# A last sample's end merged into the image stage, and group statistics taken as sums

**Profiler page.** How to read it: one execution, slowest core, us unless ns; L and a number is a source line. 1 busy time by engine, 2 the same in 40 slices (tenths; PEclk the granted TensorE clock), 3 DMA queues, 4 the chain that set the end, 5 groups by cost and what they waited for, 6 DMA issues and landing times. The chain is left out here.

```text
span 5958.0 us, 56171 instructions
## 1 busy us (share of the span) xinstructions
PE 5216.5 (88%) x11680; PEld 2146.1 (36%) x11680; DVE 5365.7 (90%) x4895; ACT 3178.3 (53%) x3625; POOL 5405.1 (91%) x2340
## 2 busy tenths in 40 slices
PE   6889998888998989889888888999888899987588
PEld 2333333333333333333333333333333333333232
DVE  4899999999999999999999999999999999999584
ACT  3555555555555555555555555555555555555341
POOL 4999999999999999999999999999999999999500
PEclk8999999999999999999999999999999999999797
DMA  4554444445444444544545445454544544455126
GB/s 111 121 127 101 119 115 120 108 109 133 105 116 109 120 121 103 126 120 100 122 120 120 106 111 132 102 118 110 120 116 104 130 114 106 113 124 122 40 62 170
DMA packets 288927, 677.30 MB, mean 114 GB/s; under 512 B 126453, under 2 KB 126869, under 8 KB 286325
## 3 DMA queue, kind: packets, MB, share of 16 engines
q1 hardware_dynamic: 285108, 665.29, 45.7%
q10 hardware_dynamic: 3520, 9.44, 0.5%
HBM read 575.86 MB, written 48.23 MB: 105 GB/s over the span
## 5 line engine op out<-in xcount | busy, mean ns | idle before, releaser
L733 POOL TENSOR_TENSOR state<-du,bt 128x1024 f32<-128x1024 f32 x1536 | 3591.2, 2359 | 55.5 <-PE ypsum L476 54.4
L476 PE MATMUL ypsum<-state,ident 128*128 128x512 f32 x6144 | 2984.6, 625 | 287.4 <-POOL state L741 179.3
L690 ACT ACTIVATE decay<-delta,aneg 128x1024 f32<-128x1024 f32 x1536 | 1704.6, 1113 | 1366.2 <-DVE state L964 1018.7
L958 DVE TENSOR_TENSOR_SCAN decay<-decay,state 128x1024 f32<-128x1024 f32 x832 | 1901.1, 2285 | 72.1 <-ACT decay L690 54.0
L476 PEld LDWEIGHTS ypsum<-state,ident 128*128 128x128 f32 x6144 | 1199.1, 200 | 1827.4 <-issue 1461.1
L741 POOL TENSOR_TENSOR state<-state,ct 128x1024 f32<-128x1024 f32 x704 | 1659.7, 2358 | 48.7 <-DVE state L958 48.5
L958 DVE TENSOR_TENSOR_SCAN state<-decay,state 128x1024 f32<-128x1024 f32 x704 | 1604.3, 2279 | 19.2 <-ACT decay L690 18.9
L964 DVE TENSOR_TENSOR state<-decay,ct 128x1024 f32<-128x1024 f32 x832 | 1015.2, 1220 | 65.5 <-DMA ct<-bc_d 4.8
L364 PE MATMUL mp<-xpad,r 96*96 96x512 f32 x1152 | 534.0, 596 | 2.5 <-DVE x L923 0.9
L364 PE MATMUL ma<-yn,selj 128*96 128x512 f32 x768 | 341.8, 595 | 3.2 <-ACT yn L631 2.1
L471 PE MATMUL ypsum<-yn,ident 128*128 128x512 f32 x384 | 236.6, 748 | 105.2 <-ACT yn L631 103.8
(11 more groups left out here) (174 smaller groups left out, 3614.0 us busy)
## 6 DMA issues: line engine op xcount, KB each, us to landing
bt<-bc_d SPq DMA_DIRECT2D x2048, 128.0 KB, 2.9
ct<-bc_d SPq DMA_DIRECT2D x2048, 128.0 KB, 4.4
du<-r SPq DMA_DIRECT2D x192, 128.0 KB, 2.4
bc_d<-r SPq DMA_DIRECT2D x64, 256.0 KB, 3.0
xin<-in_x SPq DMA_DIRECT2D x33, 384.0 KB, 3.9
du<-xrev SPq DMA_DIRECT2D x96, 128.0 KB, 2.4
du<-xwrap SPq DMA_DIRECT2D x96, 128.0 KB, 2.4
x3d<-x SPq DMA_DIRECT2D x32, 384.0 KB, 3.9
```

The costliest lines, as they stand in the source:

```text
L476: last = nc.tensor.matmul(ypsum[:, HALF * h:HALF * (h + 1)], ident[:, :], state[u % STATE_RING][:, HALF * h:HALF * (h + 1)], start=(m == 0 ...
L690: nc.scalar.activation(decay[u % DECAY_RING][:, :], delta[:, j, :], ACT.Exp, scale=aneg[:, j, n:n + 1]).then_inc(exp_done, 1)
L733: nc.gpsimd.tensor_tensor(state[u % STATE_RING][:, :], du[:, j, :], bt[m][:, :], ALU.mult).then_inc(dbu_done, 1)
L958: V.tensor_tensor_scan(h if pool_weighs(u) else d, d, h, 0.0, ALU.mult, ALU.add).then_inc(scan_done, 1)
```

**Old kernel.**

- time, median of 3 runs: 5951.45 us (5950.42 to 5951.89)
- the profiled execution: 5959.83 us, its span 5958.0 us
- PE, busy share of the span: 5216.5 us (88%)
- DVE: 5365.7 us (90%)
- ACT: 3178.3 us (53%)
- POOL: 5405.1 us (91%)
- POOL, forming inputs (line 733): 1536 instructions of 2359 ns
- POOL, weighing (line 741): 704 instructions of 2358 ns
- POOL, du times delta (line 746): 96 instructions of 2358 ns

**Reference program.**

```python
# x: 32 samples, 96 channels, 32 x 32
x = x + conv3x3_with_weights_mixed_from_8_experts(gn(x))   # routing = sigmoid(mean(gn(x)) @ w + b)
x = x + selective_scan(gn(x))   # 4 directions, 16 states, L = 1024:
                                # delta = softplus(dts @ w + bias); h = exp(delta*A)*h + delta*u*B; y = sum(h*C)
x = x + gelu(batchnorm(conv1x1(concat(gn(x), max_of_shifts_minus(gn(x))))))
x = x + conv2(spectral(conv1(gn(x))))   # fractional and ordinary 2-D transforms of 24 channels,
                                        # magnitude and phase filtered, transformed back
# gn(v): 32 groups of 3 channels; (v - mean) / sqrt(var + 1e-5) over group and image
```

**Patch.**

`tail` goes: the first block ends with the last unit's sum. The last sample's `post` steps are called from the lists of `layer_3`, between the steps of the transforms of the first 16 samples, whose images are loaded at once; the second half's images are loaded after the last sample's x1d is stored. `layer_3` keeps the PSUM banks and the buffers of the loop's end, so it has seven rooms. Its written order is otherwise permuted, too. Before PE's first step it still waits for the matrices `dft`.

In the loop, bn_stats and bn_aggr go. The sum of a channel comes out of the add that makes the tensor (or, for the first norm, from an ACT copy), PE turns it into the group's mean, ACT sums the squares of the differences in one pass over the tensor, and PE turns those into the variance. The low-rank product that makes delta has one matmul in place of two, after a DMA has put the second direction's rows under the first's; delta is formed in whole tiles in place of halves. Slots in AT move by a few places (for example POOL's du0 from 82 to 80, du1 from 95 to 92, du2 from 18 to 22; `dt` of SyncE at 71, as PE's dt00).

```diff
--- before.py
+++ after.py
...
-    return u % 2 == 1 and u % 24 != 11
+    return u % 2 == 1 and u not in (11, 35)
...
+                if s == AT["sync"]["dt"]:
+                    passed_step(prea, b, "xt1")
+                    for n in range(2):
+                        at = 64 * n + 2 * STATES
+                        sp.dma_start(xb[at + RANK + 1:at + 2 * RANK + 1, 0, :], xb[at:at + RANK, 1, :]
+                                     ).then_inc(dt_in, 16)
...
-            def group_mean(bank, steps, vsteps, b, n):
-                wait_step(pe, vsteps, b, f"ag{n}")
+            def group_mean(bank, steps, from_steps, name, parts, asteps, b, n):
+                wait_step(pe, from_steps, b, name)
                 t = ma if bank == "a" else mp
-                job(bank, steps, b, f"ga{n}", [(t[0:C, 0:2], gmean[:, :], sm[:, n - 1, 12:14])], [(vsteps, f"d{n}")])
-
-            def group_variance(bank, steps, vsteps, b, n):
-                wait_step(pe, vsteps, b, f"q{n}")
+                job(bank, steps, b, f"ga{n}", [(t[0:C, 0:1], gmean[:, :], sm[:, n - 1, SUM0 + h:SUM0 + h + 1])
+                                               for h in range(parts)], [(asteps, f"mg{n}")])
+
+            def group_variance(bank, steps, asteps, vsteps, b, n):
+                wait_step(pe, asteps, b, f"sq{n}")
                 t = ma if bank == "a" else mp
-                job(bank, steps, b, f"gb{n}", [(t[0:C, 0:1], gmean[:, :], sm[:, n - 1, 16:17])], [(vsteps, f"ve{n}")])
+                job(bank, steps, b, f"gb{n}", [(t[0:C, 0:1], gmean[:, :], sm[:, n - 1, SQUARES:SQUARES + 1])],
+                    [(vsteps, f"n1{n}")])
 
             def low_rank(bank, steps, vsteps, b, j, h):
                 t = ma if bank == "a" else mp
-                job(bank, steps, b, f"dt{j}{h}", [(t[:, :], dtw[:, j, f, :], xb[:, f, HALF * h:HALF * (h + 1)])
-                                                  for f in range(2)], [(vsteps, f"dl{j}{h}")])
+                job(bank, steps, b, f"dt{j}{h}", [(t[:, :], dtw[:, j, :], xb[:, 0, HALF * h:HALF * (h + 1)])],
+                    [(vsteps, f"dl{j}")])
...
                             wait_step(pe, prea, b, "xt1")
+                            wait(pe, dt_in, b * 32 + 32)
...
-            def root(steps, vsteps, b, n):
+            def squares(steps, psteps, b, n, bank, dst, src):
 
                 v = sm[:, n - 1, :]
-                wait_step(act, vsteps, b, f"ve{n}")
-                nc.scalar.activation(v[:, 18:19], v[:, 17:18], ACT.Ln).then_inc(steps.sem, 1)
+                wait_step(act, psteps, b, f"ga{n}")
+                nc.scalar.activation(v[:, NEGMEAN:NEGMEAN + 1], bank[0:C, 0:1], ACT.Copy, scale=-1.0).then_inc(steps.sem, 1)
+                wait_step(act, steps, b, f"mg{n}")
+                nc.scalar.activation(dst, src, ACT.Square, bias=v[:, NEGMEAN:NEGMEAN + 1],
+                                     accum_out=v[:, SQUARES:SQUARES + 1]).then_inc(steps.sem, 1)
+
+            def root(steps, psteps, b, n, bank):
+                v = sm[:, n - 1, :]
+                wait_step(act, psteps, b, f"gb{n}")
+                nc.scalar.activation(v[:, LOG:LOG + 1], bank[0:C, 0:1], ACT.Ln, bias=eps).then_inc(steps.sem, 1)
                 wait_step(act, steps, b, f"ln{n}")
-                nc.scalar.activation(v[:, 19:20], v[:, 18:19], ACT.Exp, scale=-0.5).then_inc(steps.sem, 1)
+                nc.scalar.activation(v[:, ROOT:ROOT + 1], v[:, LOG:LOG + 1], ACT.Exp, scale=-0.5).then_inc(steps.sem, 1)
...
-            def magnitude(steps, psteps, b, j, h):
-
-                wait_step(act, psteps, b, f"dt{j}{h}")
+            def magnitude(steps, psteps, b, j):
+
+                wait_step(act, psteps, b, f"dt{j}1")
                 if not first(b - 1, 0):
                     act.wait_ge(exp_done, (b - 1) * UNITS + HALF_UNITS + PASS * (j + 1))
-                nc.scalar.activation(delta[:, j, HALF * h:HALF * (h + 1)], (mp, ma)[h][:, :],
-                                     ACT.Abs).then_inc(steps.sem, 1)
+                nc.scalar.activation(delta[:, j, :], mm[:, :], ACT.Abs).then_inc(steps.sem, 1)
...
+                if s == at["su1"]:
+                    wait(act, x_in, b * 16 + 16)
+                    wait_step(act, prep, b - 1, "cv1")
+                    nc.scalar.activation(xpad[:, 1:1 + HH, 1:1 + WW], hw(xin[:, :]), ACT.Copy,
+                                         accum_out=sm[:, 0, SUM0:SUM0 + 1]).then_inc(prea.sem, 1)
+                if s == at["sq1"]:
+                    squares(prea, prep, b, 1, ma, xpad[:, 1:1 + HH, 1:1 + WW], hw(xin[:, :]))
...
-            def stats(steps, b, n, img):
                 v = sm[:, n - 1, :]
-                for h in range(2):
-                    V.bn_stats(v[:, 6 * h:6 * h + 6], img[:, HALF * h:HALF * (h + 1)]).then_inc(steps.sem, 1)
-                dve.drain()
-                V.bn_aggr(v[:, 12:14], v[:, 0:12]).then_inc(steps.sem, 1)
...
+            def add_and_sum(out, bank, add, n, h):
+
+                return V.scalar_tensor_tensor(out, bank, 1.0, add, ALU.mult, ALU.add,
+                                              accum_out=sm[:, n - 1, SUM0 + h:SUM0 + h + 1])
...
-            def sum_softplus(steps, asteps, b, j, h, t):
+
+            def sum_softplus(steps, asteps, b, j):
                 wait_step(dve, asteps, b, f"el{j}")
-                d = delta[:, j, HALF * h:HALF * (h + 1)]
-                V.scalar_tensor_tensor(d, t[:, :], 0.0, d, ALU.max, ALU.add).then_inc(steps.sem, 1)
+                V.scalar_tensor_tensor(delta[:, j, :], mm[:, :], 0.0, delta[:, j, :], ALU.max, ALU.add).then_inc(steps.sem, 1)
...
+            setup(V.memset(r2[:, :], 0.0))
...
+                        add_and_sum(xr[p][:, half], mp[0:C, :], xin[:, half], 2, h).then_inc(prev.sem, 1)
...
+                        add_and_sum(x2[:, half], ma[0:C, :], xr[p][:, half], 3, h).then_inc(pov.sem, 1)
...
+                    add_and_sum(x2[:, :], mm[0:C, :], x2[:, :], 4, 0).then_inc(pov.sem, 1)
...
-            samples_loop(dve, body, tail)
+            samples_loop(dve, body)
+        return last
...
-        bank = [ctx.enter_context(nc.psum_tensor(f"bank{i}", [128, 512], F32)) for i in range(8)]
+        bank = [ctx.enter_context(nc.psum_tensor(f"bank{i}", [128, HALF], F32)) for i in range(4)]
+        bank += [t[:, HALF * h:HALF * (h + 1)] for t in (end.ypsum, end.mm) for h in range(2)]
...
-        ROOM = 9
-        room = [sb(f"room{i}", [128, L]) for i in range(ROOM)]
+
+        room = end.room
+        ROOM = len(room)
...
+            def load_images(h, n):
+                sp.dma_start(xf[:, n, half(h)], quad(x1d, n)[:, half(h)]).then_inc(x_in[n][h], 16)
...
+            load_images(0, 2)
             sp.dma_start(dft[:], a["dft"]).then_inc(dft_in, 16)
-            for h in range(2):
-                for n in range(2, 6):
-                    sp.dma_start(xf[:, n, half(h)], quad(x1d, n)[:, half(h)]).then_inc(x_in[n][h], 16)
-            for n in range(2):
-                for h in range(2):
-                    sp.dma_start(xf[:, n, half(h)], quad(x1d, n)[:, half(h)]).then_inc(x_in[n][h], 16)
+            for n in (3, 4, 5, 0, 1):
+                load_images(0, n)
...
+            load_x3(0)
+            wait_step(sp, end.pov, NB - 1, "cb1")
+            sp.sem_inc(waits_passed)
+            for b in range(1, 5):
+                load_x3(b)
+            end.post["sync"]("x3")
+            end.post["sync"]("x1")
+            sp.wait_ge(end.x1_out, 16 * NB)
+            for n in (2, 3, 4, 5, 0, 1):
+                load_images(1, n)
+            sp.wait_ge(end.x3_out, 16 * NB)
+            sp.sem_inc(waits_passed)
+            for b in range(5, ROOM):
...
+            end.post["pe"]("cb0")
+            end.post["pe"]("cb1")
+            end.post["pe"]("ga3")
+            end.post["pe"]("gb3")
             rows(0, 0)
+            spectrum(0, 0)
+            end.post["pe"]("l0")
+            end.post["pe"]("l1")
             rows(0, 1)
-            spectrum(0, 0)
+            end.post["pe"]("ga4")
+            end.post["pe"]("gb4")
             rows(0, 2)
+            end.post["pe"]("c0")
             spectrum(0, 1)
+            end.post["pe"]("c1")
             rows(0, 3)
             spectrum(0, 2)
             rows(1, 0)
             spectrum(0, 3)
             rows(1, 1)
+            spectrum(1, 0)
...
+            end.evacuate(NB - 1, 5)
+            end.post["act"]("sq3")
+            end.post["act"]("rt3")
+            end.post["act"]("xw")
+            end.post["act"]("mz0")
+            end.post["act"]("mz1")
+            end.post["act"]("ge")
+            end.post["act"]("sq4")
+            end.post["act"]("rt4")
+            end.post["act"]("x4")
             copy_spectrum(0, 0)
             squares(0, 0)
+            end.post["act"]("c0")
+            magnitude(0, 0)
+            end.post["act"]("c1")
...
-            for s in range(0, 3):
-                turn_rows(0, s)
+            end.post["dve"]("cb0")
+            end.post["dve"]("cb1")
```

(214 more changed lines are left out.)

281 lines of the change are left out of this document (117 added, 164 removed).

**Predicted.** POOL was taken to set the loop's pace, its idle time capping the gain. From 5951 us, 37 us in the loop and 21 at the end come off and 4 at the start are added: 5897, forecast 5895, range 5858 to 5930 us.

**Outcome.** Change in run time: -1.2%.

The kernel after took 5881.6 us (median of 4 runs, 5879.81 to 5884.35), the kernel before beside it 5951.67 us. The ratio is 0.9881, with a 95% interval of 0.9866 to 0.9897: 70 us faster, 61 to 80 us by the interval.

The account below looks back on a forecast made before the run.

Parts of the forecast that it names:

- At most POOL's idle time, about 90 us, and of it 37 us: Loop: POOL's idle time, 2.9 us a sample, caps the gain; 1.2 us a sample of it is counted.
- such waits come from order as much as from load: Loop: the reason for counting only 1.2 of POOL's 2.9 idle us a sample as gain.
- Both engines that POOL waits for get lighter: Loop: PE and DVE, behind waits of 15.7 and 11.2 us in 1600, get less work; ACT gets busier.
- a way to a slower kernel: Loop: PE waits for the new DMA each sample; with ACT's passes costs 38 us, 5972 us; slower by over 0.2%: 0.05.
- ACT's long passes: Loop: they come ahead of decays; with PE's DMA wait they cost 1.2 us a sample, 38 us, giving 5972 us.
- 21 us are left: Kernel's end: gain left of 33.7 us between last norm and angle work, after 6, 4 and 3 us are taken off.
- 6 were estimated: Kernel's end: an estimated 6 us of the 33.7 us stay for ACT's copies and squares.
- 7 us were to be lost: Kernel's end: 4 us of PE waiting for the matrices before its first step, 3 us from inserted transforms.
- To the new order of the rest I give nothing: Kernel's end: the remaining reordering was credited with no gain.
- The start was to lose 4 us: Kernel's start: the extra DMA and a memset, with no loop to hide in, cost 4 us.

**Why the prediction was right, and where its terms were off.**

The change made the kernel 1.2% faster: 5881.6 us after 5951.67 us, a ratio of 0.9881 (0.9866 to 0.9897). The prediction said 5895 us, between 5858 and 5930, and faster. The direction and the two places of the gain held: shorter waits of POOL in the loop, and an end that is no longer alone. Its terms for the end and the start were sized toward too little gain, and most likely that for the loop too, so the time came out 13 us too high.

**The main cause.** POOL sets the loop's pace, and the change shortened its waits and nothing else of it. Its two large groups of instructions were busy 5250.9 us before and 5253.1 us after, while its waits for PE's sums and DVE's scans fell from 102.9 us to 54.7 us; the last sum came 48.1 us earlier. The waits fell because DVE no longer takes the group norms' statistics in passes of their own between its scans. With nothing changed in the kernel before but bn_stats reading 8 columns in place of 512, DVE had 131 us less to do, POOL waited 46.4 us, its last sum came 63.4 us earlier, and the kernel took 5891.19 us, 60 us less than before. In that kernel the wait for PE fell too, from 54.4 to 23.1 us, though PE's instructions were untouched. The reading that fits is that earlier scans bring the sums forward that free the state buffers POOL writes next; no run tried this link alone.

The clock isn't the cause. PE's mean granted clock was 0.934 in the profiled execution before and 0.922 in the faster one after. With the short statistics it was 0.944, and of that kernel's 60 us an estimated 10 to 20 us may go with it: the kernel before itself took 5938.38 and 5942.83 us in its two executions at 0.940, where its median was 5950.97 us. At least 40 us are left to the lighter DVE.

What the rest of the change did to the loop is not separated. The whole change took 228 us from DVE and brought the last sum 48.1 us earlier, the short statistics alone took 131 us and brought it 63.4 us earlier. So the other parts can't have given the loop much on balance.

The Trainium skill, in "Perfetto Trace Analysis", section "Optimizing Scalar/DVE Operations", says that work which either engine can do may be worth moving to ScalarE when DVE is saturated. The trace agrees: ACT went from 53% to 57% busy, DVE from 90% to 87%, and the loop became up to 48.6 us shorter.

**At most POOL's idle time, about 90 us, and of it 37 us.** The prediction took POOL's idle time as the most that the loop could give, and counted on less than half of it. The bound held: the kernel before had 102.9 us of such waits in all. The count came out low: the loop is 48.6 us shorter in the profiled executions, 1.5 us a sample. The profiled execution before was 8 us above its median, so the true gain lies between some 39 and 49 us, and the miss is between 2 and 12 us. The reason given for counting low was that such waits come from order as much as from load. For the waits of the kernel before it was wrong, since a lighter load alone, in the old order, gave 56.5 us of them back. For other kernels near this one it is right: with 19 of the loop's small steps at their old slots the kernel after takes 6077.27 us, ratio 1.022 to the kernel before, and with one of them, the convolution's first add, at its new slot 5949.96 us. That add holds the PSUM bank in which the change now puts the third layer's first product, and PE, which takes its steps in the written order, waited 6.7 us a sample for it in place of 3.4 us. With the statistics put back on DVE in the new order it takes 6083.76 us, ratio 1.0237. So in the new kernel the new slots and the lighter DVE need each other, while in the old kernel a lighter DVE paid with the old slots.

**Both engines that POOL waits for get lighter.** The prediction counted on a lighter PE as well as a lighter DVE. PE's low-rank product did get lighter, and was worth at most some 15 us: with two matmuls and no DMA again the kernel took 5890.34 us, ratio 0.9906 (0.989 to 0.9923), which overlaps the kernel after. The wait for that DMA, named as a way to a slower kernel, was 0.8 us a sample on PE. ACT's long passes, the other half of that way, took 1.15 us each, and DVE waited more for its decays (75 us in 1600, before 16 us). POOL's wait for DVE's scans fell all the same, from 48.5 to 30.0 us; what the later decays cost wasn't measured alone.

**Of the 33.7 us from the last norm to the angle work "21 us are left".** The time from last sum to first angle step fell by 28.1 us. After the norm 3.5 us stay, where 6 were estimated. Before it, 7 us were to be lost. PE did wait for the matrices: 7.1 us from the last sum to its first step, where it was 2.1. But the last sample's own chain took 38.6 us in place of 41.5, with the whole-tile steps and the shorter statistics, so only 2.1 us were lost. The spread order accounts for half of the gain: with all of the last sample's steps ahead of the first transform, the first angle step comes 63.3 us after the last sum in place of 49.2, and the kernel takes 5896.1 us, ratio 0.992. The other half is a remainder: loads and block boundary no longer stand between chain and transforms, and no run tried these alone.

**"To the new order of the rest I give nothing."** From the first angle step to the end it took 3.4 us less, which is within the 8 us by which the profiled execution before lay above its median. In the last 68 us of the span PE's granted clock is 0.50 before and after (the 1.2 GHz level), and PE is busy 54.9 and 55.2 us.

**The start was to lose 4 us.** POOL's first input came 0.5 us later (86.8 to 87.3 us).

The sum in the profiled executions is then -48.6 - 28.1 - 3.4 + 0.5, which is -79.6 us. The medians differ by 70 us, and the remaining 10 us lie within the spread of the executions of the kernel before (5950.42 to 5959.83 us here).

**What to carry to other kernels.**

Where one engine sets the pace at 98% busy, read its remaining waits and what each comes from; work taken off the engine behind the wait pays even if that engine is never called the bottleneck, and here 4.1 us less on DVE in each sample brought 1.8 us of POOL's waits back. After a change of a PSUM bank look for who holds it: one add two slots late (3.6 us) cost 4.0 us in each sample, 129 us in all, because PE stood at the bank and POOL's buffers came free late. A chain at the kernel's end is worth filling with the next stage's first steps, which brought the first angle step 14 us forward here.

**What the runs showed of the hardware.**

- The sum of a channel comes nearly free out of an add on DVE: with it the add of 96x512 took 670 to 674 ns and the read of the accumulator 79 ns, without it 658 to 682 ns, and a bn_stats over the same 512 columns 675 ns (150 ns over 8 columns).
- ACT's pass over 96x1024 with a sum of squares took 1150 ns and its accumulator read 186 ns. For the same tensor DVE's two bn_stats and the bn_aggr took 1.6 us.
- One add over 128x1024 took DVE 1222 ns, and two over 128x512 took 683 and 678 ns: merging halves saved 0.14 us each time.
- POOL's tensor_tensor of 128x1024 in its two large groups took 2354 to 2367 ns on average in all eight kernels, whose DVE was between 5137 and 5366 us busy. The longest, 2365 and 2367 ns, stand in a kernel with DVE at 5137 us. So in these kernels DVE's load reached POOL by way of waits and not by slowing its instructions.
